# Four-layer gated cross-attention: full-row shift products, context tiles in fours on both partition halves, heads in pairs, zero products in TensorE's waits

**Profile.** One profiled execution on the slowest core, in us unless ns is written; L12 is line 12 of the kernel. 1 busy time (PEld: TensorE's weight loads), 2 busy tenths in 40 slices (PEclk: granted clock), 3 DMA queues, 4 the chain that ended last, 5 costly groups with the idle time before them and its releaser, 6 DMA issues. The chain is left out here.

```text
span 535.5 us, 6669 instructions; the slowest of 8 cores (494.1 to 535.5 us)
## 1 busy us (share of the span) xinstructions
PE 437.0 (82%) x2050; PEld 274.1 (51%) x2050; DVE 320.0 (60%) x1276; ACT 211.7 (40%) x507; POOL 47.0 (9%) x44
## 2 busy tenths in 40 slices
PE   7969599788787988998997998999999676347632
PEld 3222235666376877355786996322545473233611
DVE  6676854997875998724425875590065543843143
ACT  1445636554479392336314111311265333311522
POOL 1345002940000000000000000000000000400000
PEclk9655556998989999988557999555599957557666
DMA  8972021001994656600000399900000000000000
GB/s 246 296 238 119 0 89 69 2 0 64 334 331 163 237 230 231 241 0 1 0 1 1 121 350 335 428 22 0 0 0 1 2 0 0 2 1 0 0 2 8
DMA packets 6614, 55.76 MB, mean 104 GB/s; under 512 B 1090, under 2 KB 2354, under 8 KB 3250
## 3 DMA queue, kind: packets, MB, share of 16 engines
q1 hardware_dynamic: 6578, 55.33, 29.6%
HBM read 55.22 MB, written 0.10 MB: 103 GB/s over the span
## 5 line engine op out<-in xcount | busy, mean ns | idle before, releaser
L1395 PEld LDWEIGHTS psum<-xn_t,slots 128*128 128x128 f32 x544 | 70.7, 208 | 1.8
L1395 PE MATMUL psum<-xn_t,slots 128*128 128x100 f32 x544 | 70.6, 291 | 0.0
L1411 PE MATMUL psum<-slots,work 128*100 128x256 f32 x208 | 51.1, 389 | 5.5 <-DVE x L1480 2.0
L2047 DVE SCALAR_TENSOR_TENSOR work<-work 128x128 f32<-128x128 f32 x200 | 43.3, 286 | 0.1
L1411 PEld LDWEIGHTS psum<-slots,work 128*100 128x100 f32 x208 | 33.1, 170 | 16.1 <-issue 4.5
L1744 ACT ACTIVATE work<-psum 128x100 f32<-128x100 f32 (+5 forms) x41 | 17.2, 420 | 58.2 <-PE psum L196 57.8
L256 ACT ACT_TABLE_LOAD x19 | 24.4, 1283 | 24.2 <-PEq L93 23.2
L1690 DVE CUSTOM_DVE_ANT_0 work<-psum,xn_all_t 100x362 f32<-100x362 f32 x16 | 8.4, 533 | 38.0 <-PE psum L1606 38.0
L196 PE MATMUL psum<-ctx,slots 128*128 128x361 f32 (+1 forms) x36 | 24.5, 808 | 3.7 <-PEq L93 3.7
L1606 PE MATMUL psum<-work 64*100 64x362 f32 (+2 forms) x64 | 23.5, 533 | 2.1 <-PEq L93 1.2
L913 PE MATMUL psum<-work 128*128 128x361 f16 x64 | 22.2, 499 | 3.2 <-ACT work L794 3.2
(11 more groups left out here) (417 smaller groups left out, 864.0 us busy)
## 6 DMA issues: line engine op xcount, KB each, us to landing
slots<-in_f_experts SPq DMA_DIRECT2D x8, 2048.0 KB, 13.5
slots<-in_f_experts SPq DMA_DIRECT2D x8, 1536.0 KB, 8.5
slots<-in_l SPq DMA_DIRECT2D x2, 2048.0 KB, 12.6
slots<-in_f SPq DMA_DIRECT2D x2, 2048.0 KB, 12.5
slots<-in_l SPq DMA_DIRECT2D x1, 4074.0 KB, 19.9
ctx_all_t<-in_l SPq DMA_DIRECT2D x1, 2496.0 KB, 18.1
ctx_all_t<-in_ctx_pairs SPq DMA_DIRECT2D x4, 541.5 KB, 7.5
slots<-in_w SPq DMA_DIRECT2D x1, 2048.0 KB, 22.4
```

What stands on the lines that cost most here:

```text
L1395: last = pe.matmul(c.psum[:, bank, j * S:(j + 1) * S], w[:, k, (f0 + j) * P:(f0 + j + 1) * P], c.xn_t[:, k, :], start=(k == 0), stop=(k == ...
L1411: last = pe.matmul(c.psum[0:S, 6 + e % 2, 0:D], h[:, u % RING_H, j, :], w_down[:, f0 + j, :], start=(f0 + j == 0), stop=(f0 + j == FT - 1))
L2047: dve.scalar_tensor_tensor(self.junk[:, l % 2, :], V[:, j, :], 1.0, U[:, n, :], ALU.mult, ALU.mult, accum_out=c.ker[:, k, l:l + 1]).then_i ...
```

**Timings so far.**

- median of 3 runs: 534.08 us (533.55 to 535.52)
- profiled execution: 537.24 us
- span of its slowest core (core 5), granted clock: 535.5 us, 0.762
- spans of cores 0 to 7, us: 501.1, 494.1, 530.4, 496.4, 496.2, 535.5, 531.8, 494.6
- granted clock of core 1: 0.842
- busy on core 5: TensorE, VectorE, ScalarE, GpSimd: 437.0, 320.0, 211.7, 47.0 us
- busy TensorE on core 1 (same instructions): 394.7 us
- first run of keys, values and queries of layer 2, core 5: about 330 to 384 us of the span, clock 0.50 from 340 to 380
- the same on core 1: about 312 to 343 us of the span, clock 1.00

**Reference program.**

```python
x, ctx = ...                       # (8,100,256), (8,361,192)
for layer in 0..3:
    x = x + tanh(g_xattn[layer]) * xattn[layer](x, ctx)
    x = x + tanh(g_ffn[layer])   * ffn[layer](x)

# L0 xattn: ternary weights, int8 activations with one scale for the whole batch
vis = bitnet(ctx, W_d2v); img = bitnet(vis, W_img)
kv0, kv1 = bitnet(img, W_att0), bitnet(img, W_att1); txt = bitnet(layernorm(x), W_txt)
# two rounds of attention of txt on kv0 and kv1, then bitnet f1, relu, bitnet f2
def bitnet(x, W):
    s = mean(|W|); qW = sign(W) * (|W| > s/2); i = max(|x|)/127
    return round(x/i) @ qW.T * (s*i) + b
# L0 ffn: 8 experts 256->1024->256, two per token, gelu
# L1 xattn: 8 heads of 64; keys = [context 361, prompt 64, own rows 100]
# L1 ffn: 8 experts, gated, 256->512->256
# L2 xattn: 16 heads of 64; keys = [null key, context 361]; k, v = ctx @ Wkv (192 -> 2*1024)
# L2 ffn: 8 experts 256->128->256
# L3 xattn: 4 heads of 32, 32 best keys, FiLM, state-space filter by Fourier products, feed-forward
# L3 ffn: ternary 256->1024->256, gated
```

**Change tried.** Seven things are changed at once. (1) In the first stage `unshift` multiplies 128 partitions, 127 of them zero, instead of one; scale and bias are put on in another order, so that the text product needs one pass less; the normalization moves from VectorE to GpSimd, GpSimd makes all signs of f1 and f2 (the second half of f2 in the stage behind, where the loads of slots 2 to 5 wait for it), and the sums that feed them come earlier. (2) The 64-row weights lie twice in SBUF, and every other tile reads the second half of the partitions. (3) `matmul_stage` can do a group of tiles together: first product of each, then second product of each. (4) Layer 2's attention takes two heads at a time. (5) Zero products stand ahead of waits of TensorE in the first stage, before every normalization, in `matmul_stage`, and in layer 3. (6) The loads of layer 1 and 2 grow by the doubled rows. (7) w_prompt and w_img give 256 output rows, the last 64 twice.

```diff
 def matmul_stage(...):
...
+            def wait_for(i):
...
                 for need in needs.get(i, ()):
+                    fill(c, pe, i % BANKS, 8 if need in NORMS else 2)
...
+            while i < len(tiles):
+                together = range(i, i + dict(groups).get(i, 1))
+                for n in together:
+                    wait_for(n)
+                for left in range(max(len(tiles[n][1]) for n in together), 0, -1):
+                    for n in together:
+                        products = tiles[n][1]
+                        if left <= len(products):
+                            last = multiply(n, products[len(products) - left])
+                            if left == 1:
+                                last.then_inc(tile_summed, 1)
+                i = together[-1] + 1
...
 def layer_norm(...):
+        @block.tensor
+        def _(pe):
+            fill(c, pe, 7, 10)
...
 class Front:
-        self.sum_rows = few.take(4, 256, dt=F16, rows=1)
-        self.minus_row = few.take(HT, dt=F16, rows=1)
+        self.sum_rows = few.take(4, 256, dt=F16)
+        self.minus_row = few.take(HT, dt=F16)
...
     def pool(self, pool):
-        for n in ("att0", "att1", "txt"):
+        for n in ("att0", "att1"):
             self.pool_signs(pool, link, n)
+        pool.wait_ge(self.rooted, 1)
+        for b in range(G):
+            pool.tensor_scalar(c.xn_all[:, b, :], c.x_all[:, b, :], c.ln_mv[:, b, 0:1], c.ln_rstd[:, b:b + 1],
+                               ALU.subtract, ALU.mult).then_inc(self.normed, 1)
+        self.pool_signs(pool, link, "txt")
         pool.wait_ge(self.f1_scaled, 1)
-        self.pool_signs(pool, link, "f1", self.POOL_F1)
+        self.pool_signs(pool, link, "f1")
+        pool.wait_ge(self.f2_scaled, 1)
+        self.pool_signs(pool, link, "f2", 0, self.EARLY_F2)
...
     def tensor(self, pe):
+        fill(c, pe, 6, 6)
         pe.wait_ge(self.peaked, PAIRS + 2 + 8)
         spread_peak(c, pe, self.amax[:, 0:1], 6, P, self.crossed)
+        fill(c, pe, 5, 8)
...
             product(8 + u, qw.img[:, :, o * P:(o + 1) * P], 1, o, p, 1 + min(p + 1, 2),
                     (4, 5, 7, 9)[p])
+            fill(c, pe, 6, 1)
...
+        fill(c, pe, 6, 8)
         pe.wait_ge(self.peaked, PAIRS + 3 + 16)
         spread_peak(c, pe, self.amax[:, 0:1], 6, P, self.crossed)
+        fill(c, pe, 5, 8)
...
     def rounds_vector(self, dve, link):
-            if 4 <= i < 4 + len(pieces):
-                name, lo = pieces[i - 4]
-                self.dve_signs(dve, link, name, slice(lo, lo + self.PIECE))
...
 def l0_feed_forward(c, front):
         def _(sp):
             c.s4d.load(sp)
-            for n in range(1, SLOTS):
+            load_slot(c, sp, 1)
+            sp.wait_ge(f2_rounded, 1)
+            for n in range(2, SLOTS):
                 load_slot(c, sp, n)
...
+def row_tiles(n):
+    return (0, slice(0, P)), (1, slice(64 * (n % 2), 64 * (n % 2) + 64))
...
 def layer2_xattn(c):
-        products = [((0, M), P, w_kv[0:r, k, o * P:(o + 1) * P], c.ctx[0:r, k, 0:M], k == 0, k == 1) for k, r in CK]
+        products = [((0, M), P, w_kv[rows, k, o * P:(o + 1) * P], c.ctx[rows, k, 0:M], k == 0, k == 1)
+                    for k, rows in row_tiles(o)]
...
-                 pool_work=total_ffn_weights, func=ACT.Exp)
+                 pool_work=total_ffn_weights, func=ACT.Exp, groups=[(0, 4), (4, 4), (8, 4)])
...
-    attention(c, "l2_attn", a, HEADS, KEYS, chunks, w_out, True, finish, filler=last_values)
+    attention_in_pairs(c, "l2_attn", a, HEADS, KEYS, chunks, w_out, finish, last_values)
```

More of the change, by code:

```diff
@@ L146, with fill @@
 NORMS = ("norm", "second_norm")
+def fill(c, pe, bank, times, cols=BANK):
+    for _ in range(times):
+        pe.matmul(c.psum[:, bank, 0:cols], c.zeros[:, 0:P], c.zeros[:, 0:cols], start=True, stop=True)
 def matmul_stage(c, name, tiles, landed=(), norms=(), needs=None, spare=None, pool_work=None, late=0, func=None,
-                 then=None):
+                 then=None, groups=()):
     needs = needs or {}
@@ L188, in _, with multiply @@
                         pe.wait_ge(*was_taken(need))
+            def multiply(i, product):
                 bank = c.psum[:, i % BANKS, :]
[L190 to L197, removed]
+                (lo, hi), rows, lhs, rhs, start, stop = product
+                if rhs is None:
+                    ident = c.ident if lhs.dtype == F32 else c.ident_b
+                    dst = bank if lhs.dtype == F32 else bank.bitcast(BF16)
+                    return pe.transpose(dst[0:rows, lo:hi], lhs, ident[0:lhs.shape[0], 0:lhs.shape[0]])
+                return pe.matmul(bank[0:rows, lo:hi], lhs, rhs, start=start, stop=stop)
+            i = 0
+            while i < len(tiles):
[10 more added lines that the diff above has]
+                i = together[-1] + 1
         @block.scalar
@@ L569, in pool_signs @@
         end = end or w.shape[1]
-        for lo in range(0, end, CUT):
+        for lo in range(start, end, CUT):
             n = min(end - lo, CUT)
@@ L667, in vector @@
         dve.tensor_reduce(self.amax[:, 0:1], top[:, 0:8], AX.X, ALU.max).then_inc(self.peaked, 1)
[L668 to L671, removed]
+        self.take_rows(dve, 1)
         dve.wait_ge(self.crossed, 2)
@@ L685, in vector @@
         self.shifts(dve, link, 1, "img", self.step["vis"])
-        self.take_rows(dve, 1)
+        dve.wait_ge(self.small_total, 1)
+        for n, name in enumerate(("txt", "att0", "att1")):
+            last = self.weight_scale(dve, link, name, c.psum[:, 7, 3 + n:4 + n])
+        last.then_inc(self.small_scaled, 1)
         dve.wait_ge(c.landed["x"], 16)
@@ L724, in vector @@
         for n in range(2):
[L725 to L734, removed]
+            at = COL_AT[f"L0_xattn_b_att{n}"]
+            dve.scalar_tensor_tensor(self.prod[f"att{n}"], self.wsc[f"att{n}"], 1.0 / 16.0, self.step["img"], ALU.mult,
+                                     ALU.mult).then_inc(self.scaled, 1)
+            dve.tensor_scalar(self.shift[:, 2, n:n + 1], c.cols[:, at:at + 1], 1.0 / 16.0, None, ALU.mult)\
+               .then_inc(self.scaled, 1)
+        dve.wait_ge(self.normed, G)
+        dve.tensor_reduce(self.x_top[0:S, 0:1], c.xn_all, AX.XY, ALU.max, apply_absolute_value=True)\
+           .then_inc(self.x_peaked, 1)
+        dve.wait_ge(self.scaled, 4)
         def take_kv(g, u):
@@ L815, in scalar, with take_kv @@
         act.wait_ge(self.inv_ready, 3)
-        for unit in ((0, 0), (1, 0), (1, 1), (2, 0), (2, 1), (3, 0), (3, 1)):
+        for unit in ((0, 0), (1, 0), (1, 1), (2, 0), (2, 1)):
             quantise(self.big, self.q, unit, self.inv["img"])
+        sum_weights("f1", self.f1_summed, slice(2048, 4096), c.t_sums[:, 9:10])
+        for unit in ((3, 0), (3, 1)):
+            quantise(self.big, self.q, unit, self.inv["img"])
+        def take_kv(g, p):
+            act.wait_ge(self.made, g + 1)
+            act.activation(self.pair_of(self.kv[:, 1, :], p), self.unit_banks(g), ACT.Identity,
+                           scale=self.prod["att1"], bias=self.shift[:, 2, 1:2]).then_inc(self.act_took, 1)
+        act.wait_ge(self.scaled, 4)
+        take_kv(21, 2)
         act.wait_ge(self.made, self.TURN + 1)
@@ L1003, in rounds_vector @@
         dve.wait_ge(*self.taken(self.TXT))
-        dve.wait_ge(self.fused_ready, 1)
+        dve.wait_ge(*self.taken(self.TXT + 1))
         add_halves(0)
@@ L1734, in _, with attention_in_pairs, score_of, take_turned @@
             finish(dve, c.psum[0:S, OUT, 0:D]).then_inc(added, 1)
+def attention_in_pairs(c, name, a, heads, keys, chunks, w_out, finish, filler):
+    N, R = heads // 2, 2
+    width = chunks[0][1]
+    TURNED, MIXED, OUT = 4, 6, 7
+    TO_TURN, TO_MIX, TO_PROJECT = 2, 3, 5
+    with c.stage(name, "cleared", "scores", "peak", "exp", "inverted", "attn", "turned", "taken", "mixed", "o_taken",
+                 "projected", "added", "filled", "fill_took") as (
+            block, (cleared, scores, peak, exp_ready, inverted, attn, turned, taken, mixed, o_taken, projected, added,
+                    filled, fill_took)):
+        def score_of(i):
+            return c.psum[0:S, i % (2 * R), 0:keys]
+        @block.tensor
+        def _(pe):
+            def score(p):
+                if p >= R:
+                    pe.wait_ge(peak, 2 * (p - R) + 2)
+                for h in range(2):
+                    r = slice(64 * h, 64 * h + 64)
+                    pe.matmul(score_of(2 * p + h), a.q_t[r, p, :], a.k_t[r, p, :], start=True, stop=True)\
+                      .then_inc(scores, 1)
+            def turn(p):
+                pe.wait_ge(attn, 2 * p + 2)
+                if p >= 1:
+                    pe.wait_ge(taken, p)
+                for h in range(2):
+                    for n in range(len(chunks)):
+                        last = pe.transpose(c.psum[0:width, TURNED + h, n * S:(n + 1) * S],
+                                            a.exp[:, (2 * p + h) % (2 * R), n * width:(n + 1) * width],
```

(105 more changed lines are left out.)

141 lines of the change are left out of this document (65 added, 76 removed).

**Predicted.** The prediction took TensorE, at a granted clock of 0.50 in stretches on slowest core 5, to bound the later half. Terms of 27 us on the path and 19 us of clock came off 534 us: 488 us, range 464 to 512.

**Effect.** The kernel now needs 11.3% less time.

The changed kernel takes 473.86 us, the median of 4 runs (472.76 to 474.82), against 533.82 us (532.18 to 535.52) for the kernel before: a ratio of 0.8875 with a 95% interval of 0.8729 to 0.9021. It is 60 us faster; 488 us were forecast.

The account below looks back on a forecast made before the run.

Parts of the forecast that it names:

- Faster, because the clock falls on the slowest core: Whole kernel: core 5, at clock 0.50 in several stretches, needs 41 us more than core 1; faster by over 0.5%, chance 0.93.
- The zero products raise the clock, 19 us: TensorE's waits: zero products fill them and may raise a fallen clock, returning 19 of some 35 us lost on core 5.
- Half products at once: 10.5 us: Layer 2 key and value products: two 64-row products run at once, saving about 10.5 us at the low clock.
- Heads in pairs: 6 us: Layer 2 scores and mixed heads: lose a third to a half, some 8 us, less coarser hand-over between engines: 6 us.
- First stage: 8 us: First stage: sign work moves from VectorE to GpSimd and one-partition shift rows become full, saving 8 us.
- Layer 1: 2.5 us: Layer 1: gives 2.5 us in the same way as layer 2.
- The way to a slower kernel, GpSimd ending last: First stage: 43 us of GpSimd signs end some 20 us late, zero products delay 15; 544 us; slower by over 0.5%, 0.04.
- The sum: Whole kernel: 27 us on the path plus 19 us of regained clock come off 534 us, giving 488 us.

**Why the kernel is 60 us faster, and where the forecast held.**

**Main cause.** The key and value products of layer 2 no longer stay at half the clock. On the slowest core layer 2's attention went from 92.7 to 59.4 us, which is 33.3 of the 64.5 us between the slowest cores of the two kernels. Of these, 25.5 us are the key and value products (46.5 to 21.0 us: 17.7 by the clock, 7.8 by less time at full clock) and 8.8 us the heads (38.1 to 29.3 us). Before, on three of eight cores, TensorE worked at a granted clock of 0.50 (1.2 GHz) through nearly all key and value products, 46.5 us against 25.5 us on a core at 1.00 (2.4 GHz). With nothing else changed in the kernel before, the context tiles in fours on both halves of the partitions and the heads in pairs brought the whole kernel from 534.8 to 506.5 us, with 58.4 to 61.6 us for that stage on all eight cores, and none of the eight stayed at 0.50. A core that never lost its clock gained 10.6 us there. Which of the two did it, the halves or the order in fours, is not shown: with the order in fours and one half only, no core fell in the profiled execution, while three others took 488 to 496 us. The largest part of the rest is the first stage, 18.8 us as a mean of the cores.

**Faster, because the clock falls on the slowest core.** Right. The forecast took 35 of the 41 us that core 5 needed over core 1 as time that the clock had cost, and this is what shrank: the spread between fastest and slowest core went from 41 to 17 us.

**"The zero products raise the clock, 19 us".** This step was mis-sized, and it named the wrong means. The zero products did raise the clock, 0.93 against 0.85 as a mean, but mostly where TensorE had little to do. With all 236 added ones taken out the median was 478.3 us against 473.9 us, and the best executions were equal, 472.6 and 472.8 us, because five cores of the changed kernel had fallen in layer 1's attention and none without them. Leaving that attention out, they win 11 us as a mean of the cores, 6.2 of it behind layer 2 and 2 in layer 1's experts; in layer 1's attention they give 2.1 us back, where they stand before work that is ready. That is some 9 us by these rows. What restored the clock where most had been lost was the form of the useful products: without any added zero product, layer 2's attention alone gave 28 us.

**Half products at once: 10.5 us.** The mechanism was right, and the term was mis-sized both ways. It was taken as half the time of the half products at the low clock, but the stage also left that clock: keys and values went from 46.5 us on the slow core to 21.0 us on the slowest after. At full clock both halves gave 5.8 us and the order in fours 2.0 us. Of the 5.8 us only 1.2 us reached the end of the stage, because the heads then wait for VectorE to round the next experts' weights, 4.49 us on core 1. The forecast had no term for that wait. The Trainium skill, page "TensorE: Matmul & The Clock Gate", section "Part 3: Packing small matmuls — row/col tiling", says that products in distinct row groups run concurrently. The trace agrees: at full clock keys and values took 23.5 us on one half and 17.7 us on both.

**Heads in pairs: 6 us.** Right. Where the heads did not stay at 0.50, pairs gave 7.2 us (65.7 us for layer 2's attention with single heads against 58.5 us with pairs, both on core 6). They also keep the new wait harmless: with the heads one at a time, and every zero product in place, the kernel took 509.3 us, 35 us more, because six of eight cores fell after that wait, stayed at 0.50 and needed 94.1 to 98.1 us for that attention. The kernel before had single heads too, but hardly a wait in front of them (0.60 us), and it ran them at full clock.

**First stage: 8 us.** Mis-sized: it measured 18.8 us as a mean of the cores. With one-row shift products and no zero products in it, hence at the old clock of 0.50, it still gained 10.7 us. In the trace of core 1 the rounds of attention went from 43.6 to 36.2 us (80.35 to 124.0 before, 65.68 to 101.9 after), where VectorE no longer makes signs; that this is the main part of the 10.7 us is read from the traces and was not run by itself. The other 8.0 us are the clock, and the full rows are what holds it: they alone gave 7.4 us, zero products alone 3.0 us.

**Layer 1: 2.5 us.** Right for the halves: with the 64-row products on one half layer 1's attention took 50.8 us, on both 48.3 us. In all it became 3.6 us shorter on a core at full clock, after the zero products had cost 2.1 us. Both kernels lose 12 us or more there on several cores, at 0.50; layer 1 still goes head by head. That is most of the 17 us that still lie between the cores.

**The way to a slower kernel, GpSimd ending last.** It is real but small. GpSimd's last sign piece of the first stage ends on core 1 at 106.9 us, the rounds at 101.9 us, and TensorE waits 5.41 us there where it had waited 1.12 us. The last sign piece, and TensorE's first product behind it:

```profile
105.73 1.15 POOL L598 TENSOR_TENSOR work<-q_signs,work 128x512 f16<-128x512 f16 x1
```

```profile
107.32 0.21 PE L1242 MATMUL psum<-zeros 128*128 128x64 f16 x1 [5.41 <-PEq L93]
```

So 4.3 us of the 7.4 us that the rounds gained went back, not the 20 us that had been put on it, as f1's signs began earlier. The later loads of the expert slots cost nothing: layer 0's experts take 68.9 us on the slowest core of both kernels.

**The sum.** 46 us were forecast and 60 measured. The total fell inside its range with some luck. The clock that came back had been put down to the zero products, which gave some 9 us. More of it came back through the full shift rows (up to 8.0 us) and layer 2's key and value products (17.7 us on the slowest core), and the new schedule of the first stage gave 10.7 us.

**What to carry to other kernels.**

When cores of one execution differ by tens of microseconds at the same instructions, compare them stage by stage before costing a change: the time of the kernel is that of the core which lost the clock. A product that fills half of the array is paid twice, once as unused array and once because the clock may stay down under it; put two on different halves and issue them next to each other before adding zero products. When a stage gets faster, look at what it then waits for: here TensorE waited up to 6.8 us for VectorE's rounding, and that wait dropped the clock of the stage behind it. Zero products paid off here mostly in the thin last stages, 6 us of 110.

**What the runs showed of the hardware.**

A busy TensorE is not enough for the full clock. In the run with single heads, core 3 was busy 10.00 us of every 10 from 340 to 390 us at 0.50, while core 6, with the same instructions, was busy just as long at 1.00:

```profile
330.00:340.00 10.00, 10.00 (x58) 5.80 (x56) 6.07 (x30) 5.88 (x15) 0.00 (x0) 1.00 0.01 2
```

The two differ by the wait in front of the stage, 3.19 and 1.81 us. That the wait is the cause was not tested: without the new zero products core 0 began its paired heads as slowly after 1.72 us. And core 1 of the run with single heads fell after 4.35 us of waiting and came back (0.85 us for a head's score product from 339 us on, 1.53 us on core 3), so why six cores stayed down is open. With pairs the first eight score products took 2.74 us after 4.49 us of waiting, and the next two 0.85 us. The Trainium skill, page "TensorE: Matmul & The Clock Gate", section "What's actually happening", has activity release the throttle. With pairs, and on core 1 with single heads, the trace agrees; on core 3, busy without a gap at 0.50 for 50 us, the measurement decides against it for these half-filled products, one at a time.

Whether pairs help because two products run at once or because equal products follow each other was not separated. Nor is it known why layer 1's heads fell on five of eight cores in the profiled changed kernel and on none without the new zero products. They fell on three in the kernel before, and on two with neither new zero products nor full shift rows, so the new zero products are not needed for that fall.
